# Softmax sums on VectorE, and the order of TensorE's work in a recurrent attention step

**Trace summary.** The page is one execution under the profiler, slowest core; times in us unless marked ns, Lnnn a source line. Parts: engine busy times, 40 slices in busy tenths (PEclk is TensorE's granted clock), DMA queues, the critical chain, the costliest instruction groups (busy, mean ns, idle before and its releaser), DMA issues.

```text
span 1205.4 us, 77979 instructions
## 1 busy us (share of the span) xinstructions
PE 1147.2 (95%) x35514; PEld 818.6 (68%) x35514; DVE 677.1 (56%) x2969; ACT 465.4 (39%) x1677; POOL 240.1 (20%) x584
## 2 busy tenths in 40 slices
PE   4999999999999999999999999999999999979998
PEld 2677767777777777777777776777777777744443
DVE  4455555555455555555555555455555555549998
ACT  1333333333333333333333333333333333329887
POOL 1011111111111111111111111111111111109997
PEclk9999999999999999999999999999999999989999
DMA  5000000000000000000000000000000000001222
GB/s 225 8 11 13 13 12 13 13 14 13 11 14 13 11 14 13 13 12 13 13 14 11 13 14 10 13 14 11 14 13 13 14 11 13 9 23 44 71 76 74
DMA packets 25465, 28.27 MB, mean 23 GB/s; under 512 B 3248, under 2 KB 19888, under 8 KB 24624
## 3 DMA queue, kind: packets, MB, share of 16 engines
q1 hardware_dynamic: 24416, 21.85, 5.7%
q10 hardware_dynamic: 720, 1.44, 0.3%
HBM read 19.08 MB, written 4.19 MB: 19 GB/s over the span
## 4 chain that ended last, share of the span: by engine, by line
PE 87%; DVE 6%; ACT 3%; issue 3%; DMA 1%; POOL 0%; SPq 0%; POOLq 0%
PE bank L759 23%; PE bank L784 19%; PE bank L887 9%; PE bank L734 8%; PE bank L777 8%; PE bank L726 4%; PE bank L723 4%; DVE neg_max L530 3%; ACT tg L410 2%; DVE aw L542 2%; PE bank L792 1%; PE bank L752 1%; PE bank L799 1%; PE bank L814 1%; DMA xa<-in_x_tbd 1%
## 5 line engine op out<-in xcount | busy, mean ns | idle before, releaser
L784 PE MATMUL bank<-vals,aw 128*8 128x128 f32 (+3 forms) x8192 | 304.7, 273 | 4.3 <-issue 3.7
L759 PE MATMUL bank<-keys,hT 128*8 128x154 f32 (+3 forms) x8192 | 293.0, 293 | 0.5 <-issue 0.4
L759 PEld LDWEIGHTS bank<-keys,hT 128*8 128x8 f32 (+3 forms) x8192 | 204.4, 88 | 59.8 <-issue 2.1
L784 PEld LDWEIGHTS bank<-vals,aw 128*8 128x8 f32 (+3 forms) x8192 | 204.2, 88 | 13.2 <-issue 10.4
L419 ACT ACTIVATE ctx_attn<-bank,bo 128x32 f32<-128x32 f32 x256 | 73.7, 288 | 281.7 <-PE bank L792 274.3
L405 ACT ACTIVATE expo<-bank,neg_max 128x154 f32<-128x154 f32 x256 | 100.0, 391 | 209.5 <-DVE neg_max L530 209.5
L558 DVE TENSOR_SCALAR vs<-bank,rden 128x128 f32<-128x128 f32 x256 | 89.7, 351 | 122.0 <-PE bank L784 106.9
L542 DVE TENSOR_TENSOR aw<-bank,cst 128x64 f32<-128x64 f32 x256 | 57.4, 224 | 132.5 <-PE bank L770 132.5
L530 DVE TENSOR_REDUCE neg_max<-bank 128x1 f32<-128x154 f32 x256 | 81.5, 318 | 81.4 <-PE bank L759 74.8
L328 POOL TENSOR_SCALAR ve<-mv 128x1 f32<-128x1 f32 x64 | 14.3, 223 | 523.4 <-DVE mv L474 523.4
L734 PE MATMUL bank<-wg,ctx_attn 128*32 128x128 f32 x2032 | 113.4, 284 | 4.1 <-issue 1.1
(11 more groups left out here) (104 smaller groups left out, 1681.4 us busy)
## 6 DMA issues: line engine op xcount, KB each, us to landing
ctx_attn<-in_ctx_dup SPq DMA_DIRECT2D x4, 1024.0 KB, 12.0
xb<-in_x_tbd SPq DMA_DIRECT2D x64, 64.0 KB, 1.9
xo<-in_x_tbd SPq DMA_DIRECT2D x16, 256.0 KB, 2.7
out<-res SPq DMA_DIRECT2D x16, 256.0 KB, 2.0
xa<-in_x_tbd SPq DMA_DIRECT2D x63, 64.0 KB, 1.8
wf<-in_w_gates ACTq DMA_DIRECT2D x1, 832.0 KB, 11.8
ew<-in_expert_w SPq DMA_DIRECT2D x1, 512.0 KB, 15.0
cst<-in_consts SPq DMA_DIRECT2D x1, 258.0 KB, 4.6
```

The lines of the kernel that those rows point to most:

```text
L759: last = mm(ps_row[g][rows_of(j, width), :], pair_of(hT[g], j * NP + i, i), keys[:, g * J * NP + j * NP + i, :], start=False, stop=(i == 0 ...
L784: last = mm(ps_val[g][rows_of(j, width), :], pair_of(aw[g], j * NP + i, i), vals[:, g * J * NP + j * NP + i, :], start=False, stop=(i == 0 ...
```

**Starting point.**

- median of 3 runs: 1214.45 us
- the profiled execution, its own time: 1207.23 us
- its span in the profile: 1205.4 us
- PE busy: 1147.2 us (95%)
- DVE (VectorE) busy: 677.1 us (56%)
- ACT (ScalarE) busy: 465.4 us (39%)
- PE busy in the loop, 300 to 500 us: 193.45 of 200 us
- granted PE clock in the loop: 1.00

**Computes.**

```python
def attend(h):
    q = h @ Wq.T
    scores = jnp.einsum('bc,bsc->bs', q, context)
    alpha = jax.nn.softmax(scores, axis=-1)
    ctx = jnp.einsum('bs,bsc->bc', alpha, context)
    return jnp.tanh(jnp.concatenate([ctx, h], axis=-1) @ Wout.T + b_out)

def step(carry, x_t):
    h, c, attn = carry
    inp = jnp.concatenate([x_t, attn], axis=-1)
    gates = inp @ W_ih.T + b_ih + h @ W_hh.T + b_hh
    i, f, g, o = jnp.split(gates, 4, axis=-1)
    c = jax.nn.sigmoid(f) * c + jax.nn.sigmoid(i) * jnp.tanh(g)
    h = jax.nn.sigmoid(o) * jnp.tanh(c)
    out = attn_out = attend(h)
    return ((h, c, attn_out), out)
```

**Modification.** The exponential no longer sums its row through ScalarE's accumulator; VectorE reduces the written exponentials and then takes the reciprocal. On TensorE's list, `x_gates(t + 1, 1)` moves from ahead of the scores to after the first group's last value products. The second group's `transpose_exp` and the first group's `transpose_attn` each move ahead of the value products of one more index (i = 2).

```diff
--- before.py
+++ after.py
@@ -217,6 +217,7 @@
         s_sc = sem("scores_ready")
         s_mx = sem("neg_max_ready")
         s_ex = sem("exp_ready")
+        s_dn = sem("exp_summed")
         s_rd = sem("rden_ready")
         s_eT = sem("exp_transposed")
         s_a = sem("weights_placed")
@@ -402,8 +403,7 @@
 
             def exps(k, g):
                 act.wait_ge(s_mx, k + 1)
-                act.activation(expo[g][:, :], ps_row[g], ACT.Exp, bias=neg_max[g][:, 0:1],
-                               accum_out=den[g][:, :]).then_inc(s_ex, 1)
+                act.activation(expo[g][:, :], ps_row[g], ACT.Exp, bias=neg_max[g][:, 0:1]).then_inc(s_ex, 1)
 
             def gates_tanh(k, g):
                 act.wait_ge(s_gates, k + 1)
@@ -550,6 +550,8 @@
 
             def one_over_sum(k, g):
                 dve.wait_ge(s_ex, k + 1)
+                dve.tensor_reduce(den[g][:, :], expo[g][:, :], AX_X, ALU.add).then_inc(s_dn, 1)
+                dve.wait_ge(s_dn, k + 1)
                 dve.reciprocal(rden[g][:, :], den[g][:, :]).then_inc(s_rd, 1)
 
             def scale_values(k, g):
@@ -839,21 +841,21 @@
                     transpose_y(t // 2 - 1, t // 2 - 2)
                 if t % 2 == 1 and t >= 5:
                     transpose_z(t // 2 - 2, t // 2)
-                if t + 1 < T:
-                    pe.wait_ge(s_tg, kb + 1)
-                    x_gates(t + 1, 1)
                 scores(ka, 0)
                 scores(kb, 1)
                 transpose_exp(ka, 0)
                 h_uses(0, t == T - 1)
                 tail_values(ka, 0)
-                values(0, (3, 2))
+                values(0, (3,))
                 transpose_exp(kb, 1)
-                values(0, (1, 0)).then_inc(s_vl, 1)
+                values(0, (2, 1, 0)).then_inc(s_vl, 1)
+                if t + 1 < T:
+                    pe.wait_ge(s_tg, kb + 1)
+                    x_gates(t + 1, 1)
                 tail_values(kb, 1)
-                values(1, (3, 2))
+                values(1, (3,))
                 transpose_attn(ka, 0)
-                values(1, (1, 0)).then_inc(s_vl, 1)
+                values(1, (2, 1, 0)).then_inc(s_vl, 1)
             h_uses(1, True)
             transpose_z(STEPS2 - 2, STEPS2 - 1)
             transpose_attn(TURNS - 1, 1)
```

**Predicted.** It took the second group's h, then gapless TensorE work to the values' end, as the bound: -0.14 + 0.28 - 0.10 = +0.04 us a turn, +5 us over 128, taken as +3 us. Predicted 1217 us, range 1204 to 1228.

**Outcome.** New time over old: 1.0052, so slower.

The changed kernel takes 1219.82 us (median of 20 runs, 1214.6 to 1226.16) against 1213.72 us (20 runs, 1208.47 to 1221.31). The ratio is 1.0052, with an interval of 1.0034 to 1.0069: slower by 6.1 us.

The account below looks back on a forecast made before the run.

Parts of the forecast that it names:

- The bound by the second h: Second group's scores: its h lands 3.14 us after the values ended, nothing shortens that, so only 0.14 us is won.
- the 0.3 to 0.4 us that it gave them: First group's scores: start at its h, 0.3 to 0.4 us earlier relative to the last values.
- The wait for the attention: Before the next turn: TensorE's idle of about 0.15 us closes, since the attention transposes move ahead of eight products.
- What the x gates cost behind it: Behind the second weights: moved x gates add 0.28 us a turn, less 0.10 us for the wait they fill.
- The sum of the path: Whole turn: -0.14 + 0.28 - 0.10 = +0.04 us, times 128 = +5 us, taken as +3 us.
- The accumulator read and the sum: First exponential: transposes could start 0.09 us earlier, but its wait is hidden; the 0.32 us VectorE sum fits a later wait.
- The transposes: Value products: the eight products moved ahead of the second transposes' place cost nothing in sum.
- behind the placed weights TensorE runs without a gap to the end of the values: End of each turn: TensorE has no idle there, so the x gates carried there add 0.28 us.
- the band within 0.5%: Whole kernel: time within 0.5% of the kernel before, chance 0.46; slower 0.32, faster by over 0.5% 0.22.

**Why the prediction was right in its number and incomplete in its reason.**

**The main cause.** The change makes the kernel 6.1 us slower (ratio 1.0052, 1.0034 to 1.0069) chiefly because, with the second group's x gates moved between the two groups' value products, TensorE runs out of fetched instructions more often. Its idle time put down to no engine is 45.6 and 40.6 us in two profiles of the changed kernel, all but 3 us of it at the ends of blocks of 256 instructions, and 25.8 and 28.0 us in two of the kernel before. With the x gates put back and all else changed it is 25.7 us; with the x gates moved alone it is 34.8 us. That such idle time costs run time was shown with 16 more instructions per turn in a hole of TensorE: the undisturbed turn (a turn without such a gap) stayed at 7.84 us, the idle time grew by 20 us and the time by 22 us, to 1242.03 us. And turn by turn the lost time is about the length of these gaps (40.2 us in the 81 turns that have 42.5 us of them). Over the two pairs of profiles the loop grew by 8.9 us on average; 1.8 us of it are longer undisturbed turns and 7.1 us lie beyond them. The second pair alone gives 1.7 and 3.0 us, so the split is uncertain; that the longer path is only about 2 us is what both pairs agree on. The x gates' place is the cause of the gaps, but not by itself of the slowdown: with them put back, and the rest of the change kept, the kernel was still 0.38% slower (1212.92 us, against 1214.52 for the whole change and 1207.76 for the kernel before), because each turn then waits for the first scaling and is 0.09 us longer. No variant without the moved transposes but with the other two parts was run.

**Why there.** Argued from the lists and waits, not run by itself: in the kernel before the loads wait for the placed weights 237 times in 256 and for the attention 228 times, so stretches without a wait are mostly about 112 and 96 instructions long there. In the changed kernel they wait only 127 and 115 times, so in many turns, from the first group's tail products to the second scaling's transposes 280 instructions run without a wait, more than one block. A block of 256 instructions lasts 8.1 / 2.15 = 3.8 us on average, but only 3.5 us at the pace of such a stretch (0.22 us for 8 loads and 8 products), and an arriving block was usable only about 1.4 us after it had landed. The traces give the whole round: a transfer starts 1.1 us (median; half of them within 0.9 to 1.3 us) after TensorE enters a block, takes 1.1 us, and TensorE enters the next block 1.4 us after the landing where it stalls. That adds up to 3.6 us, an estimate from these medians: less than the average 3.8 us of a block, more than the 3.5 us of a stretch without waits.

**The bound by the second h: right.** The prediction said that the second scores cannot follow the first's by more, since their h comes 3.14 us after the values' end by a chain that nothing shortens. It came after 3.13 us, TensorE waited for it in 123 of 128 turns (38.9 us; another 9.7 us, 51 times, went to the first h), and the second row maximum moved up from 4.64 to 4.50 us, the 0.14 us of the prediction. The first group's scores moved up by 0.19 us (from 2.19 to 2.00 us after the values' end), not by the 0.3 to 0.4 us that it gave them; nothing in its sum rests on this. The wait for the attention, which it expected to close, closed for the first group only: in the turn of the kernel before that starts at 603.11 us the two groups' waits are 0.26 and 0.17 us, in the changed kernel's at 511.35 us none and 0.34 us.

**What the x gates cost behind it: right within 0.03 us.** It forecast +0.28 us of products less 0.10 us of a filled wait. From the second row maximum to the values' end it took 3.33 us instead of 3.18, +0.15 us. The undisturbed turn so grew by about 0.015 us where +0.04 us was forecast: 2 us in all, not 5. The sum of the path was sized too large and stood in for the term that was missing.

**The accumulator read and the sum: right in the time.** It said the earlier exponential would be hidden and the sum would fit. Alone, the sum moved to VectorE gave 0.9986 (0.9967 to 1.0006); the wait for the exponential fell by 12 us and no time was won.

**The transposes: right only together.** It said that moving them costs nothing in sum. Alone they cost 0.12 us per undisturbed turn and 1.0035, by a wait for the first scaling. With the x gates in between that wait is filled and the turn is back at 7.83 us. So the parts' costs do not add in the undisturbed turn (+0.035, +0.03 and +0.12 us alone, +0.015 together). In the time this cannot be told: +0.39, -0.14 and +0.35 per cent make 0.60, the whole is 0.52, and each has an interval of about 0.2 to either side.

**What failed.** The prediction said that behind the placed weights TensorE runs without a gap to the end of the values. It took the pace of an undisturbed turn for all turns. The row of issue idle in the waits of the kernel before (10.4 us on the value products alone, 27 times) was there to be read, and the loop's mean turn (8.07 us) stood 0.25 us above the 7.82 us that the sum used. The predicted 1217 us lay 2.8 us under the measured median, inside the range. That is partly luck, by two errors of opposite sign: its sum gave the path 5 us where about 2 were found, and gave the gaps at block ends nothing, where they took some 4 of the 6 us, by what the path leaves. The outcome, slower by 0.52%, fell just outside the band within 0.5% that it held most likely (0.46), on the side that it gave 0.32.

**What to carry to other kernels.**

A period read from one clean iteration is a floor, so compare it with the loop's mean before building a sum on it; what lies between may be the supply of instructions, and then filling every wait of an engine with tens of thousands of small instructions brings less than the waits were worth, since late instructions fell into them. A hole of such an engine may take work moved into it from elsewhere, but instructions added to it are not free, even if they fit (16 more a turn cost 22 us). Try the parts of a change together as well as alone: here a move that lengthens the undisturbed turn by 0.12 us by itself does not lengthen it beside the other.

**What the runs showed of the hardware.**

A TensorE gap put down to issue stood at a 256-instruction boundary in 64 of 64 and 66 of 66 cases (between 60 and 1040 us) in two profiles of the kernel before and in 60 of 60 with the x gates put back, and ended 1.39 to 1.42 us (medians) after the 16 KB instruction transfer had landed, the transfer itself taking 1.0 to 1.1 us. The changed kernel's two profiles have 88 and 77 gaps at such boundaries. (With the x gates moved, 14 to 19 further gaps of 0.17 us, 2.3 to 3.2 us in all, stand right before the first group's scores; they are as long as the 51 waits there that the profile puts down to the first h, and probably are the same.) Adding 2.9% to TensorE's instructions in idle time (16 to about 550 a turn) cost 1.8%. Removing as many from where TensorE waits anyhow gave 0.7% for the kernel before. Without the mask products a constant gap of 0.2 us appeared before the first 128-wide transpose of a turn (63 and 62 times on the two source lines in question, 12.5 and 12.3 us), for which I have no reason.
